# The class token's chain interleaved with the first attention; a stack loaded in two halves; the first middle chain on an earlier schedule

### Which function is being tuned?

```python
h = edges(x)                                    # (16, 256, 256)
h = concatenate([cls_tok for every image, h])   # 257 tokens
h = h + attention1(layernorm(h))                # 16 heads of 16, window 128, causal
h = h + ffn(layernorm(h))
# ffn(x): x = x + attention2(rmsnorm(x) * ln1)  # rope, 4 key heads, causal
#         logits = (rmsnorm(x) * ln2) @ gate; the top 2 of 8 experts
#         x + sum over the two experts of w * (silu(h @ w1.T) * (h @ w3.T)) @ w2.T
```

### What was edited?

`cls_rest` is cut into 16 stages (`CLASS`), one at each aside of the first attention. They use the rotating PSUM banks 6 and 7 in place of banks 0 to 2, which the scores use. What stays ahead of the first scores is `cls_scale`. The stack of the second sample's first attention is loaded in two halves by heads, the first after the fourth of the eight `st` stages of the attention before it; its first four score pairs wait for the first half alone. The middle chain of the first sample takes its own, earlier table, and its stack for attention 1 is loaded at aside 11.

```diff
@@ order of the stages @@
         FIRST_FRONT = {0: ["gray"], 1: ["gray_h"], 2: ["gray_l"], 3: ["conv0"], 4: ["conv1"], 5: ["sum1"], 6: ["norm1"], 7: ["tr_y1"],
-                       8: ["q1", "lq1", "k1", "lk1"], 9: ["v1"], 15: ["queries0", "keys0"]}
+                       8: ["q1", "lq1", "k1", "lk1"], 9: ["v1"], 10: ["qpart0"], 11: ["kpart0"], 15: ["qpart1", "kpart1"]}
+        FIRST_MIDDLE = {0: ["o1"], 1: ["n1", "tr_o1"], 2: ["out1"], 3: ["sum2"], 4: ["norm2"], 5: ["hn"], 6: ["tr_y2"], 7: ["qkv2"],
+                        8: ["rope"], 10: ["qk2", "low2"], 11: ["queries1", "keys1"]}
+        CLASS = {0: ["cls_o"], 1: ["cls_out"], 2: ["cls_res"], 3: ["cls_norm2"], 4: ["cls_hn"], 5: ["cls_h"], 6: ["cls_rows"],
+                 7: ["cls_kturn"], 8: ["cls_k"], 9: ["cls_o2"], 10: ["cls_out2"], 11: ["cls_res2"], 12: ["cls_xn"], 13: ["cls_x"],
+                 14: ["cls_lgt"], 15: ["cls_pick"]}
-        FETCH = [{15: [f"queries{a}", f"keys{a}"]} for a in range(2)]
...
-                                      "cls_keys", "tr_y1", "q1", "lq1", "k1", "lk1", "queries0", "keys0", "v1", "cls_rest")]
+                                      "cls_keys", "tr_y1", "q1", "lq1", "k1", "lk1", "queries0", "keys0", "v1", "cls_scale")]
                  + lead((1, 0, 0))
-                 + run(None, (1, 0, 0), None, [(1, 1, FIRST_FRONT), (2, 0, LOAD), (2, 1, LOAD)])
+                 + run(None, (1, 0, 0), None, [(1, 0, CLASS), (1, 1, FIRST_FRONT), (2, 0, LOAD), (2, 1, LOAD)])
                  + [(1, 0, "pv30")] + lead((1, 1, 0))
-                 + run(None, (1, 1, 0), None, [(1, 0, MIDDLE), (2, 0, THIRD_FRONT), (2, 1, LATE_IMAGE), (1, 0, FETCH[1]),
-                                               (2, 0, QUERIES[0])])
+                 + run(None, (1, 1, 0), None, [(1, 0, FIRST_MIDDLE), (2, 0, THIRD_FRONT), (2, 1, LATE_IMAGE), (2, 0, QUERIES[0])])
@@ sync: the two halves @@
+            def query_part(i, s, part):
+
+                half = slice(PAIRS * part, PAIRS * (part + 1))
+                done = sem(("qhead00", "qst01")[part])
+                sp.wait_ge(sem("st"), (QUADS, PAIRS)[part])
+                sp.dma_start(qst[0][0:33:32, half].bitcast(F32), qst[0][8:41:32, half].bitcast(F32)).then_inc(done, 16)
+                sp.wait_ge(sem("qd01"), 16)
+                for c, level in enumerate((0, 0, 1, 1)):
+                    sp.dma_start(qst[0][spread(c), half].rearrange("d h q -> d (h q)").bitcast(F32),
+                                 qd[1][0][level].rearrange("(d h) f -> d (h f)", d=HD)[:, 2 * P * PAIRS * part:2 * P * PAIRS * (part + 1)])\
+                        .then_inc(done, 16)
...
+            def key_part(i, s, part):
...
+                sp.wait_ge(sem("kd01"), 16)
+                for c, level in enumerate((0, 1, 0, 1)):
...
@@ tensor @@
-            def class_rest():
-                ctr("tro", "kdma", Z.tmp[:, 0])
-                cmm("out", "troc", [(fc[:, 0:D], [(fk[k], w_out1[:, k]) for k in range(KT)])])
...
-                after(pe, "scat")
-                pe.wait_ge(sem("masks"), 4)
+            def class_turn(i, s, g, before, src):
+
+                g_free(pe, i, s, g)
+                after(pe, before)
+                for n in range(2):
+                    ins = pe.transpose(gbank(i, s, g)[:, n * P:(n + 1) * P], src[:, n * P:(n + 1) * P], ident[:])
+                ins.then_inc(sem("g_written"), 1)
+
+            def class_product(i, s, g, turned, w, width):
+
+                g_free(pe, i, s, g)
+                pe.wait_ge(*read(i, s, turned))
+                for k in range(KT):
+                    ins = pe.matmul(gbank(i, s, g)[:, 0:width], fk[k], w[:, k], start=(k == 0), stop=(k == KT - 1))
+                ins.then_inc(sem("g_written"), 1)
+            def start_scores(i, s):
+                pe.wait_ge(sem("scaled_w"), 1)
                 pe.wait_ge(sem("masks"), 4)
...
-                if p == 0:
+                if (i, s, a, p) == (0, 1, 0, 0):
+                    pe.wait_ge(sem("qhead00"), 16 * 5)
+                    pe.wait_ge(sem("khead00"), 16 * 4)
+                elif p == (PAIRS // 2 if (i, s, a) == (0, 1, 0) else 0):
                     pe.wait_ge(sem(f"qst{a}{s}"), 16 * 5 * (i + 1))
                     pe.wait_ge(sem(f"kst{a}{s}"), 16 * 4 * (i + 1))
@@ vector @@
-                for k in range(2):
-                    dve.wait_ge(sem(f"scat{k}"), 16)
-                dve.wait_ge(c, CLS.index("scat"))
-                dve.tensor_copy(Z.va[:, 0:1], small[:, 0:1]).then_inc(c, 1)
-                link(dve.tensor_copy(slots[1].khl[1][:, :, :, 0:2], Z.khl[1][:, :, :, 0:2]))
...
                 dve.wait_ge(sem(f"scat{s}"), 64 * i + 16)
+                if i == 0:
+                    dve.wait_ge(sem(f"scat{1 - s}"), 16)
```

More of the change, by code:

```diff
@@ L339, in vit_tower @@
                 "qkv2": ["qkv2a", "qkv2b"], "o1": ["o1a", "o1b"], "o2": ["o2a", "o2b"], "qk2": ["tr_q2", "tr_k2"], "tr_o2": ["tr_o2"],
-                "out2": ["out2"], "tr_x": ["tr_x"], "lgt": ["lgt"], "rank": ["rank"]}
+                "out2": ["out2"], "tr_x": ["tr_x"], "lgt": ["lgt"], "rank": ["rank"],
+                **{g: [g] for g in ("cls_o", "cls_out", "cls_h", "cls_rows", "cls_k", "cls_o2", "cls_out2", "cls_x", "cls_lgt")}}
         for a in range(2):
@@ L447, in vit_tower @@
         CLS = ["load", "start", "bn", "aggr", "var", "pow", "ln", "tr", "trc", "qkv", "kh", "kl", "vcopy",
-               "kdma", "tro", "troc", "out", "res",
[3 rows of a table removed]
+               "kdma", "bn2", "aggr2", "var2", "pow2", "va2", "vb2", "pow2b", "y2", "hn2", "kturn", "kh2", "vcopy2", "kdma2",
+               "res2", "bn3", "aggr3", "sq3", "var3", "pow3", "xn3",
                "max", "midx", "midf", "dif", "exp", "den", "w0", "w1", "oh0", "oh1", "cnt", "rank0", "pose", "posm",
-               "posd", "posi", "scat"]
+               "posd", "posi"]
         def after(eng, name):
@@ L530, in keys @@
                                  kd[s][a][part].rearrange("(d h) f -> d (h f)", d=HD)).then_inc(sem(f"kst{a}{s}"), 16)
+            def query_part(i, s, part):
[9 more added lines that the diff above has]
+            def key_part(i, s, part):
+                half = slice(PAIRS * part, PAIRS * (part + 1))
+                done = sem(("khead00", "kst01")[part])
+                sp.wait_ge(sem("kd01"), 16)
+                for c, level in enumerate((0, 1, 0, 1)):
+                    sp.dma_start(kst[0][spread(c), half].rearrange("d h q -> d (h q)").bitcast(F32),
+                                 kd[1][0][level].rearrange("(d h) f -> d (h f)", d=HD)[:, KC * PAIRS * part:KC * PAIRS * (part + 1)])\
+                        .then_inc(done, 16)
             def maxrows(i, s, a, n):
@@ L559, in _ @@
                             "keys0": lambda i, s: keys(i, s, 0), "keys1": lambda i, s: keys(i, s, 1),
+                            **{f"qpart{n}": lambda i, s, n=n: query_part(i, s, n) for n in range(2)},
+                            **{f"kpart{n}": lambda i, s, n=n: key_part(i, s, n) for n in range(2)},
                             **turned_maxima})
@@ L629, in class_deviation, with class_deviation2, class_root2, class_root3 @@
                 rsqrt(Z.va[:, 0:1], Z.rstd[:, 0:1], (c, CLS.index("pow")), (c, 1))
-            def class_rest():
+            def class_deviation2():
                 rsqrt(Z.va[:, 0:1], Z.rstd[:, 0:1], (c, CLS.index("pow2")), (c, 1))
+            def class_root2():
                 rsqrt(Z.vb[:, 0:1], Z.rr[:, 0:1], (c, CLS.index("pow2b")), (c, 1))
+            def class_root3():
                 rsqrt(Z.va[:, 0:1], Z.rr[:, 0:1], (c, CLS.index("pow3")), (c, 1))
+            def class_scatter():
                 after(pool, "posi")
@@ L681, in _ @@
                 "rope": rope_half, "scatter": scatter,
-                "cls_norm": lambda i, s: class_deviation(), "cls_rest": lambda i, s: class_rest()})
+                "cls_norm": lambda i, s: class_deviation(), "cls_res": lambda i, s: class_deviation2(),
+                "cls_norm2": lambda i, s: class_root2(), "cls_res2": lambda i, s: class_root3(),
+                "cls_pick": lambda i, s: class_scatter()})
             pool.wait_ge(sem("zpos"), 1)
@@ L729, in class_turned, with class_exp @@
                 ccopy(Z.yT[:, :, 0:P], fb[:, 0:2 * P], "trc", "tr")
[L731 to L737, removed]
+            def class_exp():
                 after(act, "dif")
@@ L810, in second_share @@
                 act.activation(z.ew[:, :, 0], z.ew[:, :, 0], ACT.Exp).then_inc(sem("etop"), 1)
-            share = {"cls_turn": lambda i, s: class_turned(), "cls_rest": lambda i, s: class_rest(),
+            share = {"cls_turn": lambda i, s: class_turned(), "cls_pick": lambda i, s: class_exp(),
+                     "cls_rows": lambda i, s: take(i, s, "cls_rows", Z.qkv[:, 0], gbank(i, s, "cls_rows")[:, 0:384]),
                      "gray_h": gray_high,
```

(67 more changed lines are left out.)

### Where does the old version spend its time?

How to read it: one execution, slowest core, us unless ns; L and a number is a source line. 1 busy time by engine, 2 the same in 40 slices (tenths; PEclk the granted TensorE clock), 3 DMA queues, 4 the chain that set the end, 5 groups by cost and what they waited for, 6 DMA issues and landing times.

```text
span 1598.8 us, 28886 instructions
## 1 busy us (share of the span) xinstructions
PE 1335.3 (84%) x9511; PEld 1075.0 (67%) x9512; DVE 886.0 (55%) x3146; ACT 552.2 (35%) x997; POOL 395.7 (25%) x550
## 2 busy tenths in 40 slices
PE   1556779899999999998999998857139999999994
PEld 0344567777777777787787777745138888888883
DVE  4343457667767777777777776734543333333331
ACT  1112324444444444443444444422312222222221
POOL 6000111122221121221221122121333333333332
PEclk9777889999999999999999999987559999999997
DMA  3213144343444345245245234221633223232324
GB/s 119 80 48 81 46 108 134 98 116 113 119 116 137 95 116 153 79 126 153 69 130 159 77 109 123 63 62 32 244 149 52 48 48 52 47 53 47 52 48 126
DMA packets 72276, 152.87 MB, mean 96 GB/s; under 512 B 12218, under 2 KB 51051, under 8 KB 67755
## 3 DMA queue, kind: packets, MB, share of 16 engines
q1 hardware_dynamic: 57866, 130.95, 28.5%
q0 software_dynamic: 14304, 20.53, 7.1%
HBM read 96.99 MB, written 56.27 MB: 96 GB/s over the span
## 4 chain that ended last, share of the span: by engine, by line
PE 64%; DMA 10%; DVE 8%; ACT 5%; issue 5%; SPq 4%; POOL 3%; POOLq 0%; DVEq 0%
PE bank L1137 6%; PE unit L1137 6%; PE unit L1024 5%; PE bank L1000 4%; DMA qst<-mT 4%; PE bank L918 4%; PE bank L950 4%; PE bank L940 4%; ACT prob L774 3%; PE unit L1152 3%; PE bank L1152 3%; PE unit L1025 3%; DMA qd<-qhl 3%; PE bank L1037 3%; PE unit L972 2%
## 5 line engine op out<-in xcount | busy, mean ns | idle before, releaser
L774 ACT ACTIVATE prob<-unit 128x768 f32<-128x768 f32 x256 | 207.6, 811 | 206.5 <-PE unit L1027 199.9
L1025 PE MATMUL unit<-qst,kst 128*128 128x256 f32 x512 | 200.8, 421 | 0.0
L1024 PE MATMUL unit<-mask_t,identb 128*128 128x384 bf16 x512 | 172.9, 338 | 26.7 <-DMA qst<-mT 21.5
L1351 DVE TENSOR_REDUCE mx<-unit 128x2 f32<-128x512 f32 (+1 forms) x256 | 175.6, 686 | 5.5 <-PE unit L973 4.6
L973 PE MATMUL unit<-kst,qst 128*128 128x256 f32 (+1 forms) x512 | 162.5, 376 | 0.0
L972 PE MATMUL unit<-mask_s,identb 128*128 128x256 bf16 (+1 forms) x512 | 140.8, 293 | 3.9 <-DVE mx L1351 3.7
L1346 DVE COPY scls<-bank 128x2 f32<-128x2 f32 x256 | 39.8, 156 | 169.3 <-PE bank L966 167.7
L419 POOL TENSOR_TENSOR idle<-small 128x1 f32<-128x1 f32 x159 | 29.9, 188 | 388.4 <-DMA acc<-yo,orow 169.6
L1000 PE MATMUL bank<-prob,v 128*17 128x256 f32 (+1 forms) x2048 | 110.6, 335 | 13.1 <-ACT prob L774 6.5
L701 POOL DMA_INDIRECT acc<-yo,orow x72 | 112.6, 1564 | 11.7 <-issue 2.3
L1027 PE MATMUL unit<-qst,kst 128*128 128x128 f32 x512 | 114.9, 224 | 0.0
(11 more groups left out here) (267 smaller groups left out, 2980.5 us busy)
## 6 DMA issues: line engine op xcount, KB each, us to landing
qst<-qd SPq DMA_DIRECT2D x128, 256.0 KB
kst<-kd SPq DMA_DIRECT2D x64, 258.0 KB, 5.6
qd<-qhl SPq DMA_DIRECT2D x32, 512.0 KB, 2.9
xin<-in_x SPq DMA_DIRECT2D x32, 384.0 KB, 6.6
xt<-hs SPq DMA_DIRECT2D x72, 132.0 KB, 2.1
kd<-khl SPq DMA_DIRECT2D x16, 516.0 KB, 3.9
w13l<-in_w SPq DMA_DIRECT2D x4, 2048.0 KB, 15.5
kst<-kd SPq DMA_DIRECT2D x64, 64.5 KB, 3.0
```

Of the source, the lines that this page charges most:

```text
L774: act.activation(prob[p % 4][:], unit[1][:, :, 0:TC], ACT.Exp).then_inc(sem("exp"), 1)
L1024: pe.matmul(o[:, 0:TC], identb[:], mask_t[:, a], start=True, stop=False)
L1025: pe.matmul(o[:, 0:2 * P], kst[a][:, key_place(n, a), 2:P + 2], qst[a][:, n], start=False, stop=False)
L1351: dve.tensor_reduce(z.mx[:, 1, heads], far[:, :, skip:KC], AX.X, ALU.max).then_inc(sem("max"), 1)
```

### How long did it take before?

| what | before |
|---|---|
| median of 3 runs | 1597.45 us (1595.76 to 1598.98) |
| profiled execution | 1600.62 us, its span 1598.8 us |
| granted TensorE clock, mean of the span | 0.932 |
| PE / DVE / ACT / POOL busy | 84% / 55% / 35% / 25% |
| PE busy share, 0 to 200 us in slices of 40 us | 0.10, 0.59, 0.58, 0.62, 0.72 |
| DMA, mean of the span | 96 GB/s |

### Did it help?

The kernel now needs 2.5% less time.

| what | before | after |
|---|---|---|
| median | 1598.22 us (4 runs, 1595.76 to 1604.19) | 1560.35 us (4 runs, 1556.60 to 1561.21) |
| ratio | | 0.9747, 95% interval 0.9715 to 0.9779 |
| span of the profiled execution | 1598.8 us | 1558.5 us |
| granted clock, mean of the span | 0.932 | 0.949 |

What follows compares the result with a forecast made beforehand. In the first 210 us TensorE was not taken as the limit: it stands still three times ahead of an attention's first scores. 11 + 8 + 8 = 27 us off 1597.45 gives 1570.5 us, likeliest range 1560 to 1585 us.

Steps and rivals of the forecast that it cites:

- the three places: In the first 210 us, TensorE stands still three times ahead of an attention's first scores; 11, 8 and 8 us back.
- the cost of the class work in the first attention: Scores start 21 us sooner, but the chain moved into the first attention lengthens it by 10 us; 11 us remain.
- The second stop: Ahead of the second attention's first scores TensorE waits 12.6 us; half a stack issued earlier gives 8 us back.
- The third term: Ahead of the third attention's first scores, a wait of 11.0 us; loading the stack at aside 11 gives 8 us back.
- The strongest way to a slower kernel: Sixteen class steps stretch the first attention by over 30 us and delay sample 1's front; about 1605 us; chance of slower 0.03.

### Why the prediction fell short

**The direction and the three places were right.** The main cause of the outcome is that the change takes away three stretches in which TensorE stood still, or ran at the low clock, ahead of an attention's first scores: the fourth attention starts 36.8 us earlier (193.84 us of the trace against 230.66 us), and 37.4 us are there when the last attention starts. Kernels with one part put in after the other show what each is worth at the fourth attention's start, with the first attention's start taken as the same in all: 17.3 us for the class token's chain run inside the first attention and nothing else, 14.5 us more for loading the second sample's stack (its queries and keys, read back from memory) in halves, and 5.0 us more for the earlier table of the middle chain (the first sample's work between its two attentions). In the other order the table gives 8.7 us and the halves 10.9 us. Forecast were 27 us; the time fell by 37.9 us by the medians and by 40.4 us by the ratio.

**The step that failed: the cost of the class work in the first attention.** The prediction let the first scores start 21 us earlier (at 70.5 us; the figures it adds, 64.7 and 5.6 us, give 70.3). It charged 10 us for moving the chain's 11 us of TensorE and 9 us of VectorE into the in-order queues, and kept 11 us of the 21 us. The first scores did come 19.8 us earlier (71.58 us against 91.41 us), and the attention grew by 2.6 us only (41.64 to 44.25 us), so 17.2 us were left. With the class work left out of the changed kernel, the attention took 41.02 us: the work costs 3.2 us there. Two things made the 10 us too large. The 11 us were read at a granted clock of 0.52, in the 30.44 us from the chain's start to the first scores, where TensorE did little else; in the attention, at 0.92, the same products take 5.2 us. And the attention had room, with TensorE busy 31.78 of 41.64 us and VectorE 16.38. The two stretches before the change, the chain's and the attention's (length, busy us of PE, PEld, DVE, ACT and POOL, granted clock, DMA share, GB/s):

```profile
60.97:91.41 30.44, 11.00 (x26) 5.65 (x27) 8.92 (x41) 2.23 (x6) 3.83 (x5) 0.52 0.32 79
```

```profile
91.41:133.05 41.64, 31.78 (x205) 24.58 (x206) 16.38 (x49) 11.91 (x21) 1.37 (x2) 0.86 0.19 65
```

Of the 3.2 us again only 0.9 us reached the second attention, since without the class work TensorE waits 2.3 us for the half stack. This step is 6.2 us of the shortfall of 9.8 us at the fourth attention.

**The second stop was undersized.** The half stack was to give 8 us back ahead of the second attention, since it needs only the end of the key store. Measured: from the first attention's last transposed pair to the second's first scores 13.32 us became 2.20 us, 11.1 us back. The half stack was issued early enough for no wait at all, while class steps held the engines. With the stack loaded whole again and the rest kept, the stop of 11.1 us was back. Here the prediction also took the wrong one of two waits. It read "23.6 us, 2 times, longest 12.6 us" as 12.6 us ahead of the second attention and 11.0 us ahead of the third. The timeline of the kernel before has it the other way round:

```profile
146.37 0.38 PE L962 MATMUL bank<-mask_s,identb 128*128 128x260 bf16 x1 [11.06 <-issue]
...
207.28 0.38 PE L962 MATMUL bank<-mask_s,identb 128*128 128x260 bf16 x1 [12.57 <-issue]
```

So the wait ahead of the second attention was 11.06 us. The forecast of 8 us left 3 us of it in place, and none was left. The second half was hidden as forecast, by four score pairs of 6.9 us and a wait of 0.6 us.

**The third term came near by luck, by other steps.** The earlier table was to give back 8 us of a wait ahead of the third attention that was read as 11.0 us. Measured, from the second attention's scores to the fourth's, 84.29 us became 75.81 us, 8.5 us. But the wait was 12.57 us long and went whole; the compressed middle chain made the second attention longer (35.13 to 39.30 us), and the third lost 4.9 us, because its first rows of maxima were late. They were issued 2.1 us after they were ready, on SyncE behind halo rows and the next stack's queries, which before the change were issued into the stop, and took 5.4 us from issue to the transposed scores in place of 2.6 us (that the queries' loads, still moving, slowed them is argued). Part of the 8.5 us belongs to the halves: with the halves kept and the old table back, the same stretch took 79.85 us against 84.30 us with neither. The old table put back alone cost 5.0 us at the fourth attention, in place of the 8 us forecast for it.

**What the prediction left out: a stop costs more than its length.** None of the three terms counts what the clock gives back. But of the 36.8 us only 24.7 us are idle time of TensorE; 12.2 us are busy time, as its products up to the fourth attention took 126.72 us at a mean clock of 0.82 before and 114.56 us at 0.92 after. In a stop the granted clock fell to 0.50, which is the lower of its two levels (1.2 GHz of 2.4), and the next 3 to 8 us of work ran at it. Fifty unused products in the stop ahead of the second attention kept the clock at 1.00 with the stop as long as ever, and the stretch from the second attention's scores to the fourth's, 84.30 and 83.35 us in two traces without them, took 81.04 us in the one trace with them. The Trainium skill, "TensorE: Matmul & The Clock Gate", section "What's actually happening", says that the clock takes one of two values, half and full, by how busy the engine was; the filled stop agrees, with 1.00 in place of 0.53 in the 8 us behind it.

**The strongest way to a slower kernel** (sixteen class steps that each hold an in-order engine for a round trip, over 30 us in all) did not come near: 3.2 us for all sixteen.

**The sum.** 17.2 + 11.1 + 8.5 = 36.8 us at the fourth attention in place of 11 + 8 + 8 = 27 us. The traces' spans differ by 40.3 us; 0.6 us more come up to the last attention's start, and the last 2.9 us lie behind it (523.5 us before, 520.6 us after), where the change touches nothing. Six traces of other kernels of this study have 517.7 to 522.5 us there, so I count the 2.9 us as spread, which is argued. The 0.6 us are small by luck: the loop between the fourth attention and the last took 837.0 to 850.3 us in these traces.

### What carries over to other kernels?

A serial chain that stands alone is priced at the clock and the idle time of its own stretch; moved into a busy, dependency-bound stage it costs what that stage has no room for, here 3.2 us for a chain that had held the first scores back by 20 us. Price it by the engines' busy share in the stage that takes it in, with TensorE's part at that stage's granted clock. When a stop is taken away, look for transfers that were issued in it on the same queue: they now stand ahead of something urgent, and may still be moving when it is issued. Count a stop at its length and the slow clock behind it. And read from the timeline which wait is which before a view's total is split.

### What did the runs show of the hardware that was not expected?

A wait of some 3 us on TensorE can cost nearly as much again behind it, and whether it comes differs between traces of one kernel. From the sixth attention's first scores to the seventh's the same products (239 or 240 in the records) ran in every kernel. The kernel before, the kernel after, the one with the class work left out, and the one with only the class chain interleaved, twice (one line of each):

```profile
289.17:324.48 35.31, 30.85 (x240) 24.96 (x240) 23.74 (x70) 14.28 (x26) 6.57 (x10) 0.90 0.25 66
```

```profile
252.54:286.62 34.08, 29.87 (x240) 23.91 (x240) 23.73 (x70) 14.28 (x26) 6.57 (x10) 0.95 0.26 69
```

```profile
251.85:282.13 30.28, 28.08 (x239) 22.72 (x239) 23.73 (x70) 14.18 (x26) 6.57 (x10) 1.00 0.27 78
```

```profile
270.31:302.15 31.84, 28.18 (x239) 22.72 (x239) 23.72 (x70) 14.29 (x26) 6.57 (x10) 1.00 0.27 73
```

```profile
271.44:306.88 35.44, 30.72 (x240) 24.83 (x240) 23.72 (x70) 14.28 (x26) 6.56 (x10) 0.90 0.25 66
```

VectorE and GpSimd are busy for the same time in all five; TensorE's clock is 0.90, 0.95, 1.00, 1.00 and 0.90. In each, TensorE waits once for a row of maxima (`qst<-mT`), for 3.4, 3.2, 1.2, 2.6 and 3.7 us in this order. The kernel before around its wait, which ends at 315.71 us:

```profile
311.00:313.00 2.00, 1.28 (x8) 0.89 (x7) 1.71 (x4) 0.68 (x2) 0.00 (x0) 1.00 0.97 205
313.00:315.00 2.00, 0.00 (x0) 0.00 (x0) 1.53 (x8) 0.44 (x1) 0.88 (x1) 0.87 0.70 157
315.00:317.00 2.00, 1.29 (x7) 1.30 (x8) 0.00 (x0) 0.00 (x0) 0.21 (x1) 0.50 0.25 74
```

In the three traces with a wait of 3.2 to 3.7 us the clock falls to 0.50 in the wait or up to 2 us behind it and stays there for 3 to 7 us; in the two with a shorter wait it stays at 1.00. So this is a stop like those above, only shorter. Of the 5.0 us between 35.31 and 30.28 us the longer wait is 2.2 us, and the rest goes with the lower clock. No run changed this wait alone, so the cause is read from the order of events. Against the shortest stretch the three with the long wait are 3.8 to 5.2 us longer, as much as a part of this change is worth.
